# Attention steps in another order on every engine, and the row one-hots of two batches on GpSimd

**Profiler page.** The page is one execution under the profiler, slowest core; times in us unless marked ns, Lnnn a source line. Parts: engine busy times, 40 slices in busy tenths (PEclk is TensorE's granted clock), DMA queues, the critical chain, the costliest instruction groups (busy, mean ns, idle before and its releaser), DMA issues.

```text
span 356.7 us, 5529 instructions
## 1 busy us (share of the span) xinstructions
PE 332.0 (93%) x1584; PEld 242.7 (68%) x1584; DVE 192.5 (54%) x476; ACT 148.8 (42%) x262; POOL 176.1 (49%) x212
## 2 busy tenths in 40 slices
PE   8999999859979899699999999899999999999992
PEld 6458678546858745375767777678777877778761
DVE  2587649943997428816588935533433344333430
ACT  2658476244514355524566362232332233232320
POOL 1757833562266604731266653653555544554333
PEclk9999999967998889958999999999999999999998
DMA  7969797399323811650246555555655566555544
GB/s 227 387 225 393 277 414 290 83 325 416 122 96 101 288 61 49 153 101 18 31 89 121 90 107 105 85 99 113 115 92 99 114 120 104 100 99 115 91 57 60
DMA packets 22300, 53.82 MB, mean 151 GB/s; under 512 B 3872, under 2 KB 3904, under 8 KB 21248
## 3 DMA queue, kind: packets, MB, share of 16 engines
q0 software_dynamic: 8800, 20.64, 31.5%
q1 hardware_dynamic: 13472, 32.83, 25.3%
HBM read 33.74 MB, written 19.73 MB: 150 GB/s over the span
## 4 chain that ended last, share of the span: by engine, by line
PE 73%; DVE 17%; issue 4%; POOL 2%; DMA 1%; ACT 1%; POOLq 1%; DVEq 1%; ACTq 0%
PE ps_e L1382 29%; PE ps_a L1409 6%; PE ps_a L1404 5%; PE ps_t L1282 4%; PE ps_r L1224 4%; PE ps_e L1202 4%; PE ps_a L1412 3%; PE ps_a L1274 3%; PE ps_e L1392 2%; PE ps_e L1191 2%; PE ps_a L1414 2%; DVE hots L587 2%; PE ps_e L1274 2%; PE ps_t L1218 1%; DVE st L519 1%
## 5 line engine op out<-in xcount | busy, mean ns | idle before, releaser
L1133 POOL DMA_INDIRECT out<-plain_ops,slot_tok x39 | 66.0, 1692 | 88.7 <-ACT plain_ops L983 51.2
L727 DVE SCALAR_TENSOR_TENSOR plain_ops<-plain_ops,probs_xg,ps_e 128x256 f32<-128x256 f32 x39 | 18.7, 480 | 86.1 <-ACT plain_ops L977 84.3
L1117 POOL DMA_INDIRECT probs_xg<-xn_dram,slot_tok x39 | 44.5, 1140 | 19.8 <-issue 12.8
L977 ACT ACTIVATE plain_ops<-ps_e 128x256 f32<-128x256 f32 x39 | 15.0, 384 | 83.0 <-PE ps_e L1382 83.0
L983 ACT COPY plain_ops<-ps_a 128x512 f32<-128x512 f32 x39 | 22.9, 587 | 47.0 <-PE ps_a L1414 28.4
L1382 PE MATMUL ps_e<-split_ops 128*128 x140 | 40.1, 347 | 0.0
L1382 PE MATMUL ps_e<-w,split_ops 128*128 x131 | 36.6, 397 | 0.0
L1382 PEld LDWEIGHTS ps_e<-split_ops 128*128 128x128 f32 x140 | 26.3, 188 | 4.9 <-issue 2.2
L1409 PE MATMUL ps_a<-w,plain_ops 128*128 x52 | 26.8, 596 | 2.1 <-DVE before L739 2.1
L1382 PEld LDWEIGHTS ps_e<-w,split_ops 128*128 128x128 f32 x131 | 24.6, 188 | 5.8
L1404 PE MATMUL ps_a<-w,plain_ops 128*128 x52 | 25.6, 616 | 3.0 <-DVE plain_ops L734 3.0
(11 more groups left out here) (203 smaller groups left out, 681.6 us busy)
## 6 DMA issues: line engine op xcount, KB each, us to landing
w<-w SPq DMA_DIRECT2D x4, 2048.0 KB, 12.8
xT_sb<-x_cols SPq DMA_DIRECT2D x4, 1024.0 KB, 7.2
w<-w SPq DMA_DIRECT2D x4, 1024.0 KB, 8.6
w<-x_rows SPq DMA_DIRECT2D x4, 512.0 KB, 9.4
rows_sb<-x_rows SPq DMA_DIRECT2D x4, 512.0 KB, 8.9
out<-w SPq DMA_DIRECT2D x4, 512.0 KB, 3.7
xn_dram<-xn_even SPq DMA_DIRECT2D x4, 512.0 KB, 6.2
out<-rows_sb SPq DMA_DIRECT2D x4, 512.0 KB, 4.0
```

What stands on the lines that cost most here:

```text
L727: nc.vector.scalar_tensor_tensor(gl[:, par, :], gl[:, par, :], xg[:, buf, bass.ds(e + N, 1)], ps_e[par][:, F:2 * F], ALU.mult, ALU.mult).t ...
L1117: nc.gpsimd.indirect_dma_start(xg[:, buf, :], None, xn_dram[0:rows, :], bass.IndirectOffsetOnAxis(ap=slot_tok[:, j:j + 1], axis=0)).then_i ...
L1133: nc.gpsimd.indirect_dma_start(out[0:rows, :], bass.IndirectOffsetOnAxis(ap=slot_tok[:, j:j + 1], axis=0), y_sb[:, par, :], None, compute_ ...
```

**Timings so far.**

| what | value |
|---|---|
| median of 3 runs | 357.66 us (356.46 to 360.48) |
| profiled execution | 358.76 us, its span 356.7 us |
| TensorE busy | 332.0 us (93%) |
| VectorE busy | 192.5 us (54%) |
| GpSimd busy | 176.1 us (49%) |
| ScalarE busy | 148.8 us (42%) |
| chain that ended last | TensorE 73%, VectorE 17%, issue 4%, GpSimd 2% |
| 60 to 80 us | TensorE busy 14.57 us, VectorE 15.28, granted clock 0.84 |
| 100 to 120 us | TensorE busy 17.27 us, VectorE 17.90, granted clock 0.91 |
| 120 to 140 us | TensorE busy 18.08 us, VectorE 7.50, granted clock 0.83 |
| 140 to 160 us | TensorE busy 16.68 us, VectorE 11.73, granted clock 0.81 |
| 200 to 357 us | TensorE busy 147.83 us, VectorE 60.42, granted clock 0.99 |

**Reference program.**

```python
q = ctx @ Wq.T + bq;  k = ctx @ Wk.T + bk          # ctx (4, 512, 256), q and k (4, 512, 128)
attention = softmax(q @ k.T)                       # (4, 512, 512)
x = x + tanh(g_xattn[0]) * (layernorm(x) @ attention.T)   # x (4, 512, 512)
xn = layernorm(x)                                  # 2048 rows
scores = sigmoid(xn @ Wg.T) + bias;  top_k = the two best experts of a row
w = sigmoid weights of the two, divided by their sum
y = sum over the two e of (silu(xn @ W1[e].T) * (xn @ W3[e].T) * w[e]) @ W2[e].T
out = x + tanh(g_ffn[0]) * y
```

**Change tried.** The step of batch 0 gets a function of its own. In the others, `add_table` and `fill_table` come later among the energies, `compare` and `choose` come ahead of the residuals, `positions` later, and `route_weights` goes to the next step. norm1 and norm2 are spread differently, norm2 and its scales work on two tiles at once, and norm1 of the last batch is done in the step before. GpSimd makes the row one-hots of batches 0 and 1, as eight comparisons of 128x128; those of batches 2 and 3 stay on VectorE. In the last step two small pieces of TensorE's routing are put inside an attention tile. `SPLIT_FROM` moves three of its four numbers up by one. ScalarE's list is put in the matching order (left out below), and scales1 works on four tiles at once (left out too).

```diff
@@ -56,7 +56,7 @@
 PADS = 2 * P
 GATHERS = 4
 PEELED = 14
-SPLIT_FROM = (3, 5, 7, 10)
+SPLIT_FROM = (4, 6, 7, 11)
 WARMING = 9
 W2_SPLIT_FROM = PEELED - 1
 assert KN == NB == 4 and T == 4 and KF == 2 and COLS == P and BLOCKS % GATHERS == 3 and (BLOCKS - 1 - PEELED) % GATHERS == 0
...
@@ -513,12 +514,17 @@
                 nc.vector.scalar_tensor_tensor(x_t, (ps_av_last if last else ps_av)[t][:], ln_scale[b % 2][:, t:t + 1], x_t,
                                                ALU.mult, ALU.add).then_inc(x2_ready, 1)
-            def norm2(b, t):
-                dve.wait_ge(x2_ready, T * b + t + 1)
-                then(nc.vector.bn_stats(st2[:, t, :], x_bufs[b % 2][:, t, :]))
+            def norm2(b, h):
+                tiles_h = (2 * h, 2 * h + 1)
+                dve.wait_ge(x2_ready, T * b + 2 * h + 2)
+                for t in tiles_h:
+                    last = nc.vector.bn_stats(st2[:, t, :], x_bufs[b % 2][:, t, :])
+                then(last)
                 own_wait()
-                nc.vector.bn_aggr(mv2[:, t, :], st2[:, t, :]).then_inc(mv2_ready, 1)
+                for t in tiles_h:
+                    last = nc.vector.bn_aggr(mv2[:, t, :], st2[:, t, :])
+                last.then_inc(mv2_ready, 1)
             def w13_low(k, h):
...
@@ -580,6 +586,11 @@
                 ids = token_id[:, b * T:(b + 1) * T]
                 then(nc.vector.tensor_tensor(val[:], ids.unsqueeze(1).broadcast_to([P, TOPK, T]), pos_row[:], ALU.subtract))
+            def hand_rows():
+                nc.vector.tensor_copy(carry_cols[:], carry[:].unsqueeze(2).broadcast_to([P, E, LB]))
+                nc.vector.tensor_copy(pos_row_f[:], pos_row[:]).then_inc(pos_ready, 1)
             def row_hots():
                 nc.vector.tensor_copy(carry_cols[:], carry[:].unsqueeze(2).broadcast_to([P, E, LB]))
...
@@ -652,56 +663,75 @@
                 nc.vector.tensor_tensor(xgT_lo[:, par, 0:n, :], ps_t[par][:, 0:n, :], xgT_hi[:, par, 0:n, :],
                                         ALU.subtract).then_inc(xgT_lo_ready, 1)
+            def first_step():
+                norm1(0, 0)
+                norm1(0, 1)
+                top(1, 0)
+                top(1, 1)
+                inverse(1, 0)
+                top(1, 2)
+                inverse(1, 1)
+                inverse(1, 2)
+                top(1, 3)
+                residual(0, 0)
+                inverse(1, 3)
+                residual(0, 1)
+                norm2(0, 0)
+                for j in range(KN):
+                    probsT_low(1, j)
+                residual(0, 2)
+                residual(0, 3)
+                norm2(0, 1)
             def step(b):
+                if b > 1:
+                    route_weights(b - 2)
                 norm1(b, 0)
-                norm1(b, 1)
-                if b > 1:
-                    add_table(b - 2)
                 top(b + 1, 0)
                 top(b + 1, 1)
                 inverse(b + 1, 0)
                 top(b + 1, 2)
+                if b > 1:
+                    add_table(b - 2)
                 inverse(b + 1, 1)
+                norm1(b, 1)
                 inverse(b + 1, 2)
-                if b > 0:
-                    compare(b - 1)
                 top(b + 1, 3)
+                inverse(b + 1, 3)
+                if b == NB - 2:
+                    norm1(b + 1, 0)
+                compare(b - 1)
+                choose(b - 1)
                 residual(b, 0)
-                inverse(b + 1, 3)
                 residual(b, 1)
-                if b > 0:
-                    choose(b - 1)
                 norm2(b, 0)
-                norm2(b, 1)
-                if b > 0:
-                    positions(b - 1)
+                if b == NB - 2:
+                    norm1(b + 1, 1)
                 for j in range(KN):
                     probsT_low(b + 1, j)
                 residual(b, 2)
-                if b > 0:
-                    row_hots()
+                positions(b - 1)
+                hand_rows()
                 residual(b, 3)
-                if b > 0:
-                    col_hots(b - 1)
-                    route_weights(b - 1)
-                norm2(b, 2)
-                norm2(b, 3)
+                col_hots(b - 1)
+                if b < NB - 2:
+                    norm2(b, 1)
             def last_step(b):
+                route_weights(b - 2)
+                residual(b, 0, True)
                 add_table(b - 2)
                 candidates(0)
-                norm1(b, 0)
+                norm2(b - 1, 1)
                 select(0)
-                norm1(b, 1)
+                residual(b, 1, True)
                 take_blocks(0)
-                for t in range(2):
-                    residual(b, t, True)
+                residual(b, 2, True)
                 norm2(b, 0)
+                residual(b, 3, True)
                 turn_low(0, 0)
-                norm2(b, 1)
-                residual(b, 2, True)
-                residual(b, 3, True)
             for i in range(T):
                 top(0, i)
...
@@ -754,8 +785,7 @@
                 if s == 0:
                     compare(last_b - 1)
                 elif s == 1:
-                    norm2(last_b, 2)
-                    norm2(last_b, 3)
+                    norm2(last_b, 1)
                 elif s == 2:
                     col_hots(last_b - 1)
                     route_weights(last_b - 1)
...
@@ -1054,56 +1095,75 @@
...
+            def row_hots(b):
+                pool.wait_ge(pos_ready, b + 1)
+                if b > 0:
+                    pool.wait_ge(table_done, b)
+                own_wait()
+                for k in range(TOPK):
+                    for t in range(T):
+                        last = nc.gpsimd.tensor_scalar(row_hot[:, k, t, :], iota_f[:], pos_row_f[:, k, t:t + 1], 1.0,
+                                                       ALU.is_equal, ALU.mult)
+                last.then_inc(row_hot_ready, 1)
+            def first_step():
+                scales1(0)
+                for i in range(T):
+                    normalise_probs(1, i)
+                scales2(0, 0)
+                for t in range(T):
+                    xT_low(1, t)
             def step(b):
-                if b > 0:
-                    scales2(b - 1, 2)
-                    scales2(b - 1, 3)
-                scales1(b, 0)
-                scales1(b, 1)
-                for i in range(T):
-                    normalise_probs(b + 1, i)
+                if b > 1:
+                    store_weights(b - 2)
+                scales2(b - 1, 1)
+                normalise_probs(b + 1, 0)
+                normalise_probs(b + 1, 1)
+                scales1(b)
+                normalise_probs(b + 1, 2)
+                normalise_probs(b + 1, 3)
                 scales2(b, 0)
-                scales2(b, 1)
-                for t in range(T):
+                xT_low(b + 1, 0)
+                row_hots(b - 1)
+                for t in range(1, T):
                     xT_low(b + 1, t)
-                if b > 0:
-                    store_weights(b - 1)
+                if b == NB - 2:
+                    scales1(b + 1)
             def last_step(b):
-                scales2(b - 1, 2)
-                scales2(b - 1, 3)
-                scales1(b, 0)
-                scales1(b, 1)
+                store_weights(b - 2)
+                scales2(b - 1, 1)
                 rows = rows_there(0)
                 pool.wait_ge(tp_done, KN * NB)
                 for j in range(GATHERS):
                     gather(j, j, rows, True)
-                    if j == 1:
-                        scales2(b, 0)
-                        scales2(b, 1)
-                scales2(b, 2)
-                scales2(b, 3)
+                scales2(b, 0)
+                scales2(b, 1)
             def store_weights(b):
                 pool.wait_ge(w_ready, b + 1)
...
@@ -1236,6 +1297,8 @@
             def fill_table(b):
                 pe.wait_ge(onehot_ready, b + 1)
+                if b < NB - 2:
+                    pe.wait_ge(row_hot_ready, b + 1)
                 for k in range(TOPK):
                     for t in range(T):
                         nc.tensor.matmul(ps_table, col_hot[:, k, t, :], row_hot[:, k, t, :],
...
@@ -1255,7 +1318,7 @@
                 nc.tensor.matmul(ps_slot[:, lo:hi], table[:], sel[:, lo:hi], start=True, stop=True)
                 nc.tensor.matmul(ps_blk[:, lo:hi], col_code[:], sel[:, lo:hi], start=True, stop=True).then_inc(slots_done, 1)
-            def attend(b, t, last=False):
+            def attend(b, t, last=False, under=None):
                 pe.wait_ge(xT_hi_ready, T * b + t + 1)
                 if last:
...
@@ -1273,6 +1336,8 @@
                             pe.wait_ge(pt_lo_ready, KN * b + k + 1)
                         mm = nc.tensor.matmul((ps_av_last if last else ps_av)[t][:], x_part[:, k, t * P:(t + 1) * P], p_part[:, k, :],
                                               start=(n == 0 and k == 0), stop=(n == 2 and k == KN - 1))
```

(158 more changed lines are left out.)

**Effect.** The kernel now needs 1.5% more time.

The changed kernel takes 362.81 us (median of 4 runs, 362.77 to 363.67), the kernel before 357.23 us on the same chip. The ratio is 1.015, with a 95% interval of 1.009 to 1.021: slower by 1.5%. The profiled span is 361.0 us against 356.7.

What follows compares the result with a forecast made beforehand. The prediction took TensorE, busy 93% of the span, to bound the kernel, with VectorE holding it up early and in the first dozen slots. It summed 5.0 + 1.5 + 1.5 - 0.4 = 7.6 us, so 350 us, range 344 to 356.5.

Steps and rivals of the forecast that it cites:

- GpSimd's eight comparisons: Row one-hots moved to GpSimd: 0.35 to 0.45 us each, about 3.2 us a batch, said to have slack.
- The 1.77 us: VectorE time of the row one-hots, which the change takes off its queue ahead of the router's matmuls.
- the other side: Comparisons of 0.9 us or more delay normalised rows 4 us, batches 2 and 3; 362 us; slower by over 1%: 0.09.
- The 4.3 us wait for the table: Batch 2's step: router matmuls' wait plus slow matmuls behind it cost 8.0 us; 5.0 us of gain kept.
- a wait for the first exponential: Batch 2's step: the fourth energy now waits behind VectorE's column one-hots, norm2, route_weights and half of norm1, 2.5 us.
- The last step: The norm1 chain leaves the path to the first gather, a gain of 1.5 us.
- the later split: Expert slots: VectorE's first 2.3 us subtraction leaves slot 2; 1.5 us gained, less 0.4 us for three unsplit tiles.

**Why the prediction was wrong.**

The forecast was 350 us, a gain of 7.6 us; the kernel became 5.6 us slower, 362.81 against 357.23.

**The main cause is GpSimd's eight comparisons, and the step that failed is their size and the slack given to them.** The prediction put one at 0.35 to 0.45 us, about 3.2 us a batch, from a 128x512 multiplication of 0.69 us, and said that this has slack. Eight took 6.96 us. The size fits a multiplication and not a comparison: a 128x128 multiplication, run for comparison in a kernel of its own, takes 0.38 us, a comparison of the same size 0.71. Two of each batch's eight took longer still, in the first batch 1.45 and 1.33 us, begun while VectorE ran its two 128x1024 operations for the column one-hots (69.38 to 71.90 us):

```profile
L1129 POOL TENSOR_SCALAR hots<-iota_f,pos_row_f x16: 708/710/1454, 69.0 to 112.3; 128x128 fp32r<-128x128 f32 x16
...
69.38 1.22 DVE L609 TENSOR_TENSOR hots<-iota_f,pos_col 128x1024 fp32r<-128x1024 f32 x1
70.63 1.27 DVE L611 TENSOR_TENSOR hots<-hots,val 128x1024 fp32r<-128x1024 f32 x1
```

(The first line is the shortest, median and longest time in ns.) The Trainium skill, GPSIMD Engine Reference, Specifications, says that GpSimd shares its SBUF interfaces with VectorE and contends with VectorE instructions that have two inputs in SBUF; those two do, and the trace agrees, 1.33 to 1.45 against 0.71 us. The same page's Engine selection names VectorE for elementwise additions, multiplications and maxima on a tile. In the kernel before VectorE made all eight one-hots in one operation, 1.22 us in the slots, and 2.30 us in the steps of batches 1 and 2, where it ran beside GpSimd's x's low part:

```profile
64.24 2.30 DVE L587 TENSOR_TENSOR hots<-iota_f,pos_row 128x1024 fp32r<-128x1024 f32 x1
```

The 1.77 us that the prediction took off VectorE's queue is the mean of these.

There was no slack either. x's low part for batch 3 stands behind the comparisons in GpSimd's queue, and TensorE waited 5.6 us for it in the last step. With the comparisons back on VectorE and all else as changed, the kernel took 353.24 us, 9.6 us less. Put alone into the kernel before, they made it 9.2 us slower (365.53 against 356.34). Both directions give nearly the same price. No run put the comparisons behind all four tiles of x's low part, so how much of it is their length and how much their place in the queue isn't separated. The prediction did name slow comparisons as the other side, at 0.9 us each (6.96 / 8 is 0.87) and 362 us. Its path was only in part the right one: it had the normalised rows come late, for which TensorE waited 1.6 us, and not x's low part, for which it waited 5.6. That its 362 us lies so near the measured time is partly luck. It gave this side too small a chance.

**The 4.3 us wait for the table: removed, but all of the gain was given back.** The prediction put this wait and the slow matmuls behind it at 8.0 us and kept 5.0, taking off 2.5 us for a wait for the first exponential and 0.5 us of slow clock. The table's wait did go, and that for the exponential didn't come (with the comparisons on VectorE it was 1.0 us). Two others came in the same step: 1.6 us for the normalised rows, which GpSimd's comparisons held up and which goes with them, and 3.1 us for the router's late rows, now turned behind ScalarE's last exponentials. TensorE came out slow: sixteen router matmuls took 3.58 us and the next attention tile 5.27 instead of 3.31, at a granted clock of 0.52 (88.4 to 97.0 us). From its first projection to batch 2's third attention tile the step took 26.4 us (70.53 to 96.94) against 25.7 (64.92 to 90.62). With the comparisons on VectorE it took 23.9 (70.69 to 94.55), a gain of 1.8 us where 5.0 were forecast.

**The step of batch 1 was left out of the sum.** It ran without a wait before. The evacuations are ScalarE's copies of the turned rows that TensorE made for the router; in this step too they now stand behind the last exponentials, and a 2.0 us wait and a slow stretch came in, 5.8 us by batch 1's third tile. With two of them moved ahead of two exponentials the changed kernel took 359.30 us, 3.5 us less; with the comparisons on VectorE too, 350.02 us. So of the 12.8 us between the changed kernel and that one, 9.6 are GpSimd's and 3.2 the evacuations'. A part of this step's loss stays open: with the wait down to 0.24 us the next attention tile still took 4.49 us, against 3.36 before.

**The last step: 1.5 us forecast, a loss in fact.** From batch 3's second tile to the first gathered rows it took 27.1 us (107.55 to 134.67) against 20.6 (101.51 to 122.06). With the comparisons on VectorE it was 19.8 us (105.14 to 124.98), a gain of 0.7. Part of the shortfall is the first gather, which landed after 8.06 us instead of 4.83. A load of 1 MB and two stores, 0.7 to 1.2 us behind it, went out at 127.24 and 127.74 us, where before that load went out at 113.30, ahead of the gather at 117.18. The same goes with the comparisons on VectorE (load 0.7 us behind the gather, which landed after 8.0 us), and with GpSimd's one-hots alone in the kernel before the load went out 3.9 us ahead and the gather landed after 6.0. That the load and the stores slow the gather is argued from these traces only; no run took them away.

**The slots: right in kind, too small.** The prediction gave 1.5 us for the later split, less 0.4. The 3.0 us wait in slot 2 went, and 8.2 us were made good between the first gathered rows and slot 11 (74.1 us against 82.3). With the old split slots the changed kernel took 369.02 us, 6.2 us more, and in its trace the same stretch took 77.1 us. So 3.0 of the 8.2 us are the later split's, twice what was forecast, and 5.2 come with the new order, for which the sum had nothing. With the old split and the new order the wait is still there (2.6 us against 3.0), but not the slow stretch behind it: the projection takes 1.95 us against 3.03, and the next slot's first six matmuls 2.74 against 4.40. Why TensorE isn't slow there is open.

**What to carry to other kernels.**

Price an operation on GpSimd by its own kind: here a comparison cost nearly twice a multiplication of the same size (0.71 against 0.38 us), and more while VectorE worked on large tiles. Before work is moved to an engine that looks half idle, read what stands behind it in that engine's queue, and when TensorE needs it. When a step is reordered to remove one wait, walk every engine's list for the short operation that now stands behind a long one, in all steps and not only in the one with the wait.

**What the runs showed of the hardware.**

- GpSimd's price by kind: 128x128 multiplication by a scalar 0.38 us, comparison 0.71 us, written as fp32 or fp32r; a 128x512 multiplication 0.69 us. As an estimate from the two multiplications, an element of a row costs (0.69 - 0.38) / 384 = 0.8 ns, and the fixed part is 0.28 us; the comparison's element then costs (0.71 - 0.28) / 128 = 3.4 ns, if its fixed part is the same.
- A GpSimd comparison took 1.33 to 1.45 us beside VectorE's operations on 128x1024 with two inputs, instead of 0.71, and VectorE's own two (1.22 and 1.27 us) took about what they take in the slots of the kernel before (1.22 and 1.23). In the kernel before VectorE's row one-hots (64.24 us) ran beside GpSimd's subtractions of 128x512, which have two inputs as well: they took 2.30 us instead of 1.22, and of the two subtractions beside them one took 2.25 us instead of 1.30, the other 1.34.
- In the changed kernel TensorE was slow behind a wait of 2.0 us: the next sixteen router matmuls took 3.30 us instead of 1.85, at a granted clock of 0.57 (52.0 to 59.9 us) against 1.00 (43.0 to 50.0 us).
